# First attention into feed-forward: order of the variance, buffers of the last weights, and the first gate and up products by 256 tokens

## The chip, the cores and the metric

The kernel runs on one core of one Trainium2 chip. Its engines are TensorE (PE in the profile, with PEld for its weight loads), VectorE (DVE), ScalarE (ACT), GpSimd (POOL) and SyncE (SP), which issues the DMAs. The metric is the device time of one execution in microseconds; of each kernel the median of some runs is compared. One execution is taken with the profiler, and the rows below are of that one.

## What is computed

Activations x of 8 batches of 128 tokens and width 512 pass four layers in fp32, each added to its input. The first two matter here:

```python
x = x + _L0_xattn_ref(_layernorm(x, axis=-1), ctx_4096, mask_BxSxS2_bk0, ...)
x = x + _L0_ffn_ref(_layernorm(x, axis=-1), ...)
x = x + _L1_xattn_ref(_layernorm(x, axis=-1), ctx_4096, ctx_4096, mask_1x1xSxS2_bk0, ...)
x = x + _L1_ffn_ref(_layernorm(x, axis=-1), ...)
```

```python
# first attention: 32 heads of 128
h_q, h_k, h_v = x @ w_q.T, key_value_states @ w_k.T, key_value_states @ w_v.T
score = softmax(h_q h_k^T + position_bias, masked)
out = (score h_v) @ w_out.T
# feed-forward: 1376 inner rows
gate = jax.nn.silu(x @ w_gate.T + b_gate)
up = x @ w_up.T + b_up
return (gate * up) @ w_down.T + b_down
```

## The kernel before, in words

The code is written in phases, `cross_attention_phase`, `ffn_phase`, a grouped attention and a last phase. Each phase gives one function per engine, and an engine runs the functions of the phases one behind the other. The order on each engine is written out by hand; semaphores join the engines, and there is no scheduler. The residual `resid` stays in SBUF as 8 blocks of 128 tokens, one for each batch.

**Products.** fp32 precision comes from three matmuls: `product` (lines 50 to 54) takes both operands as a rounded part (`_hi`) and the rest (`_lo`) and sums lo x hi, hi x lo and hi x hi in PSUM (lines 55, 56, 57 of the profile). So each weight goes through three steps: SP loads it into a raw buffer (`rawA`, `rawB`, `rawV`, `rawO`), ACT copies it rounded into `wt?_hi`, and POOL subtracts to `wt?_lo`. There are four such buffers, A, B, V and O, and all phases share them. SP loads a raw buffer again once both halves are split (`w_hi`, `w_lo` counted), and ACT overwrites `_hi` once PE has run the last product that read it (`proj_ready`).

**First attention.** 16 pairs of heads; for each, PE makes q and k of head a (weights A), the output product of the pair before (weights O), the values (V), and q and k of head b (B). The last pair, `body(PAIRS - 1, False, True)`, runs `output(g)` for the pair before at its end. Behind it the last two heads are finished in the tail: `first_head(b)` and `output_part(b, h)` give the output of batch b in bank b % 4. DVE adds each bank into `resid` (L810, `output_batch`).

**The norm between the layers** (class `Norm`), block by block: DVE takes statistics (L165) and `mean_and_variance` (L169, here M); POOL makes three small steps, `factors` (L176, L178, L181); ACT writes `normed` (L197, two buffers, so block b waits for the turning of block b-2); PE turns it with four transpositions into one of banks 4 to 7 (`turn`, L206); ACT copies the bank rounded into `xT_hi` (`high`, L215), DVE subtracts to `xT_lo` (`low`, L220). On ACT `high(b-2)` stands behind `normalise(b)`. On DVE `low(b-3)` stands between the statistics and the variance of block b. PE turns block b-3 behind output batch b; blocks 5 to 7 are turned inside the first products of the feed-forward. POOL then adds a bias row to all eight blocks of `resid` (`add_row`, L190).

**Feed-forward.** 10 chunks of 128 inner rows and one of 96. `gate_up(c, par, n)`: n = 0, 1 are gate, 2, 3 are up; n % 2 is the half of the 1024 tokens. Each is 12 matmuls of 512 columns into bank n. The gate and up weights stand in A and B by turns, the down weights in V and O. ACT computes Silu (L1215), DVE the product with up (L1251, `hidden`), ACT and POOL split it, and PE runs the down product one chunk later (L55 to L57 with `f_hid`), which DVE adds to `resid` (L1239). In chunk 0 (`first`) PE waits for four turned blocks (`lo_ready`), runs gate of half 0, turns block 5, runs up of half 0, turns 6 and 7, and runs half 1.

**Early weights** (class `Early`): the first weights of a phase are loaded and split by the phase before. Before, these are gate and up of chunk 0 (A) and down of chunk 0 (V). `split_hi` stands in ACT's tail of the attention, `split_lo` on POOL between the last output weights and the factors.

**The front.** SP loads the halves of the first key weights, the context, x in four parts of two blocks, and the first V weights between parts 1 and 2. PE warms up, computes the first keys, and then by turns turns two blocks of scaled x (L512) and computes a group of values.

## Time and profile before

| | us |
|---|---|
| runs: median (lowest to highest of 3) | 1712.2 (1711.76 to 1714.85) |
| the profiled execution | 1711.17 |
| its span | 1709.4 |
| PE busy | 1666.9 (98%), 9420 matmuls |
| PE weight loads busy | 1446.9 (85%) |
| DVE busy | 863.2 (50%) |
| ACT busy | 664.3 (39%) |
| POOL busy | 690.8 (40%) |

The page cuts the span into 40 slices. PE is busy for 9 tenths or more of each but three: the first (8), the one from 855 to 897 (7) and the last (7). The chain that ended last lies on PE for 93% of the span. So the other engines matter where PE waits for them, and the waits and the timeline of those places are what is to be read. Matmuls overlap: the time from start to start is the cost of one in a row of them, and the duration shown is longer.

### The profile page before, as it was taken

What the parts mean: (1) busy time and instruction counts of PE and PEld (TensorE: products, weight loads), DVE (VectorE), ACT (ScalarE), POOL (GpSimd) and SP (SyncE); (2) the same over time, 40 slices, a digit from 0 to 9 for tenths busy, and PEclk for the clock granted to TensorE, in tenths of its full rate; (3) what the DMA queues carried; (4) which work ended last, traced back from release to release, by engine and by line L of the source; (5) the groups of instructions that cost most, each with busy time, mean ns of one, the idle gap of its engine ahead of it and who ended that gap; (6) DMA issues with size and microseconds to landing.
All of it is one profiled execution on the core that took longest, in us unless ns stands there. A gap on an engine that the chain in (4) does not pass through costs nothing.

```text
span 1709.4 us, 26201 instructions
## 1 busy us (share of the span) xinstructions
PE 1666.9 (98%) x9420; PEld 1446.9 (85%) x9420; DVE 863.2 (50%) x1430; ACT 664.3 (39%) x1789; POOL 690.8 (40%) x505
## 2 busy tenths in 40 slices
PE   8999999999999999999979999999999999999997
PEld 7888888888888888888857887878888788888875
DVE  5543344433444334443443435766657556765673
ACT  6432233322333223332242222566546546554551
POOL 4622343223432234322254343554435435453442
PEclk9999999999999999999999999999999999999998
DMA  5110110101101011010001111110011110100101
GB/s 205 53 52 28 52 52 25 52 28 52 52 25 52 28 52 52 25 52 28 20 25 56 50 38 41 51 49 25 32 43 39 44 38 31 43 27 26 50 13 49
DMA packets 30898, 74.99 MB, mean 44 GB/s; under 512 B 5776, under 2 KB 10256, under 8 KB 30832
## 3 DMA queue, kind: packets, MB, share of 16 engines
q1 hardware_dynamic: 30832, 74.10, 12.8%
q8 instruction: 43, 0.70, 0.2%
q14 instruction: 23, 0.19, 0.0%
HBM read 71.99 MB, written 2.10 MB: 43 GB/s over the span
## 4 chain that ended last, share of the span: by engine, by line
PE 93%; POOL 2%; DVE 2%; ACT 1%; issue 1%; DMA 1%; SPq 0%; DVEq 0%; ACTq 0%; POOLq 0%
PE banks L55 27%; PE banks L57 26%; PE banks L56 26%; PE banks L469 3%; PE banks L452 3%; PE banks L1515 3%; PE banks L461 2%; PE banks L1522 1%; DMA rawV<-in_x_wV 1%; PE banks L206 0%; ACT xT_hi L215 0%; POOL rstd L178 0%; DVE resid L1239 0%; PE banks L512 0%; DVE xT_lo L220 0%
## 5 line engine op out<-in xcount | busy, mean ns | idle before, releaser
L937 POOL TENSOR_TENSOR x_probs<-x_probs,x_inv 128x512 f32<-128x512 f32 x64 | 66.6, 1041 | 462.2 <-DVE x_inv L778 462.2
L1946 POOL TENSOR_TENSOR g_swapped<-g_swapped,rawB 128x512 f32<-128x512 f32 x80 | 103.7, 1299 | 181.8 <-ACT g_swapped L1653 181.7
L631 ACT COPY x_pT<-banks 128x512 f32<-128x512 f32 x64 | 37.5, 587 | 336.0 <-PE banks L461 336.0
L55 PE MATMUL banks<-wtV_hi,cT_lo 128*128 128x256 f32 x512 | 145.3, 284 | 0.0
L57 PE MATMUL banks<-wtV_hi,cT_hi 128*128 128x256 f32 x512 | 144.9, 283 | 0.0
L56 PE MATMUL banks<-wtV_lo,cT_hi 128*128 128x256 f32 x512 | 144.8, 283 | 0.0
L786 DVE COPY x_k<-banks 128x512 f32<-128x512 f32 x60 | 41.5, 692 | 135.6 <-PE banks L57 135.6
L786 DVE COPY x_v<-banks 128x512 f32<-128x512 f32 x60 | 41.5, 691 | 127.7 <-PE banks L57 127.7
L55 PE MATMUL banks<-wtV_hi,g_att_lo 128*128 128x512 f32 x256 | 105.0, 410 | 0.0
L623 ACT ACTIVATE x_probs<-x_probs,x_top 128x128 f32<-128x128 f32 x256 | 99.3, 392 | 13.0 <-DVE x_top L769 13.0
L55 PE MATMUL banks<-wtO_hi,x_att_lo 128*128 128x512 f32 x256 | 103.3, 404 | 0.0
L55 PE MATMUL banks<-xT_hi,wtO_lo 128*128 128x512 f32 x256 | 102.9, 402 | 0.0
L810 DVE TENSOR_TENSOR resid<-banks,resid 128x512 f32<-128x512 f32 x128 | 84.0, 685 | 36.6 <-PE banks L57 36.6
L57 PE MATMUL banks<-wtO_hi,x_att_hi 128*128 128x512 f32 x256 | 101.0, 394 | 0.0
L57 PE MATMUL banks<-wtV_hi,g_att_hi 128*128 128x512 f32 x256 | 100.7, 393 | 0.0
L1786 DVE TENSOR_TENSOR g_turned_by<-banks,rawB 128x512 f32<-128x512 f32 x80 | 55.2, 690 | 89.7 <-ACT g_swapped L1653 89.4
L56 PE MATMUL banks<-wtV_lo,g_att_hi 128*128 128x512 f32 x256 | 100.3, 392 | 0.0
L57 PE MATMUL banks<-xT_hi,wtO_hi 128*128 128x512 f32 x256 | 100.0, 391 | 0.0
L56 PE MATMUL banks<-wtO_lo,x_att_hi 128*128 128x512 f32 x256 | 100.0, 391 | 0.0
L56 PE MATMUL banks<-xT_lo,wtO_hi 128*128 128x512 f32 x256 | 100.0, 391 | 0.0
L56 PEld LDWEIGHTS banks<-wtV_lo,cT_hi 128*128 128x128 f32 x512 | 98.2, 192 | 0.7
L55 PEld LDWEIGHTS banks<-wtV_hi,cT_lo 128*128 128x128 f32 x512 | 98.2, 192 | 0.5
(232 smaller groups left out, 4866.6 us busy)
## 6 DMA issues: line engine op xcount, KB each, us to landing
rawV<-in_x_wV SPq DMA_DIRECT2D x16, 512.0 KB, 3.2
rawO<-in_x_wO SPq DMA_DIRECT2D x16, 512.0 KB, 3.9
rawO<-in_g_wQ SPq DMA_DIRECT2D x16, 512.0 KB, 3.2
rawV<-in_g_wO SPq DMA_DIRECT2D x16, 512.0 KB, 3.2
rawA<-in_x_wA SPq DMA_DIRECT2D x15, 512.0 KB, 4.6
rawB<-in_x_wB SPq DMA_DIRECT2D x15, 512.0 KB, 3.2
rawA<-in_f_gu SPq DMA_DIRECT2D x5, 512.0 KB, 3.3
rawB<-in_f_gu SPq DMA_DIRECT2D x5, 512.0 KB, 3.3
```

The source lines that it names most:

```text
L55: pe.matmul(out, w[1], x[0], start=start, stop=False)
L56: pe.matmul(out, w[0], x[1], start=False, stop=False)
L57: return pe.matmul(out, w[0], x[0], start=False, stop=stop)
L452: mm = pe.matmul(banks[:, SCORE_BANK + j, tok(i)], q[:, tok(b)], k_[:, slot, tok(b)], start=True, stop=True)
L469: mm = pe.matmul(banks[:, TURN_BANK + j, tok(i)], v[:, b, tok(slot)], pT[:, j, tok(i)], start=True, stop=True)
L623: e = nc.scalar.activation(probs[:, b, :], probs[:, b, :], ACT.Exp, bias=top[:, b:b + 1], accum_out=total[:, b:b + 1])
L786: dve.tensor_copy(dst, banks[:, bank, :]).then_inc(proj_free, 1)
L810: dve.tensor_tensor(resid[:, b, :], banks[:, b % PROJ_BANKS, :], resid[:, b, :], ALU.add)\
L937: pool.tensor_tensor(probs[:, part, :], probs[:, part, :], rows, ALU.mult).then_inc(probs_ready, 1)
L1515: mm = pe.matmul(banks[:, QUARTER_BANK + j, tok(t)], q[:, h, tok(b)], k_[:, tok(b)], start=True, stop=True)
L1786: dve.tensor_tensor(out, bank, wide(cos), ALU.mult).then_inc(proj_free, 1)
L1946: pool.tensor_tensor(part, part, sin[:, :].unsqueeze(1).to_broadcast([P, HB, P]), ALU.mult)\
```

## The change

Five things are done.

1. At the front, SP loads the first V weights ahead of the second part of x, and PE waits for the split V weights behind the first two turned blocks, not ahead of them.
2. The output weights of the last pair are split from `rawO` into `wtV` (`last_output_weights`), as soon as the last values are computed, and the tail reads `wtV`.
3. `Early` covers chunks 0 and 1 of the feed-forward: gate and up in A and B, down in V and O. A is split within the last pair, B behind the last exponentials, V behind the norm, O in chunk 0. SP loads B and O as part of `Early.load`; `raw_split` is gone. ACT runs one element of Silu behind the last exponentials (`load_table`), so that the table of Silu is loaded there.
4. DVE takes M(b) ahead of low(b-3).
5. Gate and up of chunk 0 are done in parts of 256 tokens (`gate_up_part`), each when its two blocks are turned. POOL spreads the eight row adds: two among the factors, three behind the V split, three in chunk 0.

```diff
@@ cross_attention_phase, sync @@
+            load("V", 0, True)
             x_load(1)
-            load("V", 0, True)
@@ tensor, start @@
-                pe.wait_ge(w_hi["V"], 1)
-                pe.wait_ge(w_lo["V"], 1)
                 for n in range(4):
                     turn_x(2 * n)
                     turn_x(2 * n + 1)
+                    if n == 0:
+                        pe.wait_ge(w_hi["V"], 1)
+                        pe.wait_ge(w_lo["V"], 1)
                     values_of(n, V0 + n)
...
@@ scalar @@
+            def last_output_weights():
+                act.wait_ge(raw_in["O"], DMA * PAIRS)
+                act.wait_ge(proj_ready, seq_v(PAIRS - 1, 3) + 1)
+                nc.scalar.copy(wt[LAST_O][0][:, :], raw["O"][:, :]).then_inc(w_hi["O"], 1)
...
                     weights("O", g, seq_out(g, 7))
+                else:
+                    after.split_hi(act, "A", (proj_ready, seq_a(g, 3) + 1))
                 probs_turned(a, 0)
                 probs_turned(a, 1)
+                if last:
+                    last_output_weights()
...
             exps(tail, 1)
-            used = {"A": (proj_ready, seq_a(PAIRS - 1, 3) + 1), "V": (proj_ready, seq_v(PAIRS - 1, 3) + 1)}
-            weights("O", PAIRS - 1, seq_out(PAIRS - 1, 7))
+            core.load_table(ACT.Silu)
+            after.split_hi(act, "B", (proj_ready, seq_b(PAIRS - 1, 3) + 1))
+            act.wait_ge(proj_ready, seq_out(PAIRS - 1, 7) + 1)
...
-            after.split_hi(act, used)
             for b in range(B + 2):
...
+            after.split_hi(act, "V", (proj_ready, seq_out(PAIRS, 7) + 1))
@@ vector @@
                 norm.statistics(dve, b)
+                norm.mean_and_variance(dve, b)
                 if b >= 3:
                     norm.low(dve, b - 3)
-                norm.mean_and_variance(dve, b)
@@ gpsimd @@
-            weights("O", PAIRS - 1)
-            after.split_lo(pool)
+            after.split_lo(pool, "B")
             for b in range(B):
                 norm.factors(pool, b)
+                if b >= B - 2:
+                    norm.add_row(pool, b - (B - 2))
+            after.split_lo(pool, "V")
+            for b in range(2, 5):
+                norm.add_row(pool, b)
@@ ffn_phase, tensor @@
+            def gate_up_part(n, t):
+
+                which, half = n // 2, n % 2
+                at = half * HALF + t * 2 * P
+                for k in range(DC):
+                    w_at = (which * DC + k) * P
+                    mm = product(pe, banks[:, n, t * 2 * P:(t + 1) * 2 * P], [w[:, w_at:w_at + P] for w in gu[0]],
+                                 [s[:, k, at:at + 2 * P] for s in xT], k == 0, k == DC - 1)
+                if t == 1:
+                    mm.then_inc(proj_ready, 1)
...
@@ ffn_phase, scalar, chunk 0, behind both Silu @@
+                if isinstance(c, int) and c == 0:
+                    weights_early.split_hi(act, "O", before.hooks["used_output"])
@@ ffn_phase, gpsimd, chunk 0 @@
                     pool.tensor_tensor(hid[1][0:m, par, cut], hidden[0:m, par, cut], f32(hid[0][0:m, par, cut]),
                                        ALU.subtract).then_inc(hid_lo, 1)
+                    if isinstance(c, int) and c == 0:
+                        before.norm.add_row(pool, 5 + half)
+                if isinstance(c, int) and c == 0:
+                    before.norm.add_row(pool, B - 1)
+                    weights_early.split_lo(pool, "O")
```

The order in the built programs shows the three places that the prediction speaks of. The line numbers of the changed kernel are a few higher. PE at the front: `centred` is the scaled x that is turned, the 256 wide products are values. Before:

```order
L57 MATMUL banks<-cT_hi,wtB_hi 128x512
L512 MATMUL banks<-ident,s_centred 128x128 [waits x_w_loV,s_x_scaled,x_w_hiV,s_ident_in]
L512 MATMUL banks<-ident,s_centred 128x128 x3
L512 MATMUL banks<-ident,s_centred 128x128 [waits s_x_scaled]
L512 MATMUL banks<-ident,s_centred 128x128 x3
L55 MATMUL banks<-wtV_hi,cT_lo 128x256 [waits x_proj_free]
```

Changed:

```order
L57 MATMUL banks<-cT_hi,wtB_hi 128x512
L516 MATMUL banks<-ident,s_centred 128x128 [waits s_x_scaled,s_ident_in]
L516 MATMUL banks<-ident,s_centred 128x128 x3
L516 MATMUL banks<-ident,s_centred 128x128 [waits s_x_scaled]
L516 MATMUL banks<-ident,s_centred 128x128 x3
L55 MATMUL banks<-wtV_hi,cT_lo 128x256 [waits x_proj_free,x_w_loV,x_w_hiV]
```

The wait for the V weights has moved behind the eight transpositions.

DVE in the norm of blocks 3 and 4 (BN_AGGR is M). Before:

```order
L165 BN_STATS stats<-resid 128x6 [waits x_proj_free]
L220 TENSOR_TENSOR xT_lo<-banks,xT_hi 128x4x128 [waits n1_hi_ready]
L169 BN_AGGR moments<-stats 128x2 [waits n1_stats_done]
L810 TENSOR_TENSOR resid<-banks,resid 128x512 [waits x_proj_ready]
L165 BN_STATS stats<-resid 128x6 [waits x_proj_free]
```

Changed:

```order
L168 BN_STATS stats<-resid 128x6 [waits x_proj_free]
L172 BN_AGGR moments<-stats 128x2 [waits n1_stats_done]
L223 TENSOR_TENSOR xT_lo<-banks,xT_hi 128x4x128 [waits n1_hi_ready]
L824 TENSOR_TENSOR resid<-banks,resid 128x512 [waits x_proj_ready]
L168 BN_STATS stats<-resid 128x6 [waits x_proj_free]
```

M and the low half have changed places in each block from 3 on.

POOL from the last probabilities on. Before:

```order
L937 TENSOR_TENSOR x_probs<-x_probs,x_inv 128x512 [waits x_inv_ready] x2
L923 TENSOR_TENSOR wtO_lo<-rawO,wtO_hi 128x1024 [waits x_w_hiO]
L131 TENSOR_TENSOR wtA_lo<-rawA,wtA_hi 128x1024 [waits f_w_higu]
L131 TENSOR_TENSOR wtV_lo<-rawV,wtV_hi 128x512 [waits f_w_hidown]
L176 TENSOR_SCALAR var_eps<-moments 128x1 [waits n1_moments_done]
```

Changed:

```order
L134 TENSOR_TENSOR wtA_lo<-rawA,wtA_hi 128x1024 [waits f_w_higu]
L1028 TENSOR_TENSOR wtV_lo<-rawO,wtV_hi 128x1024 [waits x_w_hiO]
L951 TENSOR_TENSOR x_probs<-x_probs,x_inv 128x512 [waits x_inv_ready] x2
L134 TENSOR_TENSOR wtB_lo<-rawB,wtB_hi 128x1024 [waits f_w_higu]
L179 TENSOR_SCALAR var_eps<-moments 128x1 [waits n1_moments_done]
```

Two splits have gone ahead of the last probabilities, the B split follows them, and the V split stands behind the factors.

## Rows read from the trace of the kernel before

**Rows 1.** Waits of PE, whole span: us in total, times, longest.

```profile
PE banks L55 <- DVE xT_lo L220: 8.9, 3, 4.1
```

**Rows 2.** Timeline of PE, border: start, us, instruction [idle before <- releaser].

```profile
869.25 0.66 PE L206 MATMUL banks<-ident,normed 128*128 128x128 f32 x4 [4.04 <-ACT normed L197]
...
883.50 0.77 PE L55 MATMUL banks<-xT_hi,wtA_lo 128*128 128x512 f32 x1 [4.07 <-DVE xT_lo L220]
...
901.01 0.47 PE L55 MATMUL banks<-xT_hi,wtB_lo 128*128 128x512 f32 x1 [1.49 <-issue]
...
912.01 0.39 PE L55 MATMUL banks<-wtV_hi,f_hid_lo 128*128 128x512 f32 x1
```

**Rows 3.** Windows: length, busy (count) of PE, PEld, DVE, ACT, POOL, clock, DMA.

```profile
870.00:875.00 5.00, 5.00 (x21) 4.03 (x21) 2.05 (x4) 2.34 (x4) 1.87 (x5) 0.68 0.00 0
```

**Rows 4.** Timeline of DVE in the norm.

```profile
864.63 0.18 DVE L169 BATCH_NORM_AGGREGATE moments<-stats 128x2 f32<-128x6 f32 x1
...
868.46 0.69 DVE L165 BATCH_NORM_STATS2 stats<-resid 128x6 f32<-128x512 f32 x1
872.33 0.69 DVE L220 TENSOR_TENSOR xT_lo<-banks,xT_hi 128x512 fp32r<-128x512 f32 x1 [3.17 <-ACT xT_hi L215]
872.94 0.17 DVE L169 BATCH_NORM_AGGREGATE moments<-stats 128x2 f32<-128x6 f32 x1
...
876.38 0.17 DVE L169 BATCH_NORM_AGGREGATE moments<-stats 128x2 f32<-128x6 f32 x1
```

**Rows 5.** Timeline of ACT, tail of the attention and norm.

```profile
854.09 1.04 ACT L643 CAST wtO_hi<-rawO 128x1024 fp32r<-128x1024 f32 x1 [7.46 <-PE banks L57]
...
868.38 0.81 ACT L197 ACTIVATE normed<-resid,shift,rstd 128x512 f32<-128x512 f32 x1 [4.54 <-POOL shift L181]
...
871.02 0.81 ACT L197 ACTIVATE normed<-resid,shift,rstd 128x512 f32<-128x512 f32 x1 [0.50 <-POOL shift L181]
871.74 0.56 ACT L215 CAST xT_hi<-banks 128x512 fp32r<-128x512 f32 x1
874.46 0.81 ACT L197 ACTIVATE normed<-resid,shift,rstd 128x512 f32<-128x512 f32 x1 [2.16 <-POOL shift L181]
...
892.84 1.28 ACT L1215 ACT_TABLE_LOAD   x1
```

**Rows 6.** Timeline of POOL: a split at the front, and the border.

```profile
11.93 1.81 POOL L941 TENSOR_TENSOR wtB_lo<-rawB,wtB_hi 128x512 fp32r<-128x512 f32 x1 [6.57 <-ACT wtB_hi L647]
...
865.74 1.27 POOL L131 TENSOR_TENSOR wtV_lo<-rawV,wtV_hi 128x512 fp32r<-128x512 f32 x1
...
888.16 9.99 POOL L190 TENSOR_TENSOR resid<-resid,row 128x512 f32<-128x512 f32 x8
898.54 2.37 POOL L1266 TENSOR_TENSOR wtB_lo<-rawB,wtB_hi 128x1024 fp32r<-128x1024 f32 x1 [0.39 <-ACT wtB_hi L1201]
```

**Rows 7.** Timeline of PE at the front.

```profile
21.20 1.06 PE L512 MATMUL banks<-ident,s_centred 128*128 128x128 f32 x8 [1.23 <-POOL wtV_lo L923]
22.02 0.36 PE L55 MATMUL banks<-wtV_hi,cT_lo 128*128 128x256 f32 x1
...
24.98 1.04 PE L512 MATMUL banks<-ident,s_centred 128*128 128x128 f32 x8
```

**Rows 8.** Timelines of DVE, ACT and POOL at the front.

```profile
15.89 1.29 DVE L821 BATCH_NORM_STATS2 stats<-resid 128x6 f32<-128x512 f32 x2 [0.47 <-DMA resid<-in_x]
...
17.23 1.06 ACT L643 CAST wtV_hi<-rawV 128x1024 fp32r<-128x1024 f32 x1 [5.37 <-DMA rawV<-in_x_wV]
...
18.36 2.58 POOL L923 TENSOR_TENSOR wtV_lo<-rawV,wtV_hi 128x1024 fp32r<-128x1024 f32 x1 [2.36 <-ACT wtV_hi L643]
...
19.14 1.34 ACT L667 ACTIVATE s_centred<-s_centred,s_scale 128x512 f32<-128x512 f32 x2
```

**Rows 9.** Timeline of PE in the last phase, behind its second such wait.

```profile
1701.64 0.47 PE L55 MATMUL banks<-wtA_hi,xT_lo 128*128 128x512 f32 x1 [2.09 <-DVE resid L2127]
...
1702.65 0.63 PE L56 MATMUL banks<-wtA_lo,xT_hi 128*128 128x512 f32 x1
```

More of the change, by code:

```diff
@@ L1007, in body, with last_output_weights @@
                 bias(a + 1, 1)
+                if last:
+                    after.split_lo(pool, "A")
+                    last_output_weights()
+            def last_output_weights():
+                pool.wait_ge(w_hi["O"], PAIRS)
+                pool.tensor_tensor(wt[LAST_O][1][:, :], raw["O"][:, :], f32(wt[LAST_O][0][:, :]), ALU.subtract)\
+                    .then_inc(w_lo["O"], 1)
             start()
@@ L1046, in ffn_phase @@
         bias_in = [sem(f"f_bias_in{par}") for par in range(2)]
-        gu_in = [weights_early.raw_in["gu"], sem("f_gu_in1")]
-        d_in = [weights_early.raw_in["down"], sem("f_d_in1")]
+        gu_in = [weights_early.raw_in["gu", n] for n in range(2)]
+        d_in = [weights_early.raw_in["down", n] for n in range(2)]
         gu_hi, gu_lo = weights_early.w_hi["gu"], weights_early.w_lo["gu"]
@@ L1229, in scalar @@
                     "A": (proj_ready, seq_gu(FULL, 3) + 1)}
-            after.split_hi(act, used)
+            for kind in "BAO":
+                after.split_hi(act, kind, used[kind])
         def vector(dve):
@@ L1273, in body @@
                 m = rows(c)
-                if not isinstance(c, int) or c < FULL:
+                if not isinstance(c, int) or 0 < c < FULL:
                     weights(c + 1, 1 - par)
@@ L1280, in body @@
                                        ALU.subtract).then_inc(hid_lo, 1)
-            for b in range(B):
-                before.norm.add_row(pool, b)
+                    if isinstance(c, int) and c == 0:
[3 more added lines that the diff above has]
+                    weights_early.split_lo(pool, "O")
             loop(pool, body)
-            after.split_lo(pool, ("B", "A"))
+            after.split_lo(pool, "B")
+            after.split_lo(pool, "A")
         return Phase(sync, tensor, scalar, vector, gpsimd, norm, last_down=last_down, gates_done=gates_done,
```

115 lines of the change are left out of this document (60 added, 55 removed).

## The prediction

> **What bounds the kernel now.** I read the waits of PE first, since PE is busy for 98% of the span and nearly everything that ends late is a matmul. Of its waits one line leads: 8.9 us for `xT_lo` in three waits [rows 1]. The timeline of PE puts the longest of them in one place with others, the border between the first attention and the feed-forward: 4.04 us before the first transposition of `normed` at 869.25, 4.07 us before the first gate matmul at 883.50, 1.49 us at 901.01 [rows 2]. The reader is to see in those rows that from 901.01 on no idle time is marked: the 48 gate and up matmuls of chunk 1 run from there to 912.01, 0.229 us each. So 901.01 is the moment that counts; what makes it earlier makes the end earlier, as the feed-forward loop behind it is bound by PE. Two stretches also run at a lower clock: after the 4.04 us wait the granted clock was 0.68 over 5 us [rows 3], that is partly at 1.2 GHz and not at 2.4.
>
> Why is PE late? The DVE rows show a chain. Token block b is added, its statistics are taken, and `mean_and_variance` (M) follows. From b = 3 on the low half of block b-3 stands ahead of M(b). M(3) began at 872.94 though its statistics began at 868.46, because DVE waited 3.17 us for `xT_hi` [rows 4]. M(3) is what GpSimd needs for the factors, and ACT for `normed(3)` at 874.46, 1.52 us after M(3) [rows 4, 5]. ACT's `high(b-2)` stands behind `normed(b)`, the low half behind that: a circle of 3.44 us per block (872.94 to 876.38). The start of the chain is late too: M(0) ran at 864.63, but `normed(0)` only at 868.38, since GpSimd was splitting weights until 867.01 [rows 4 to 6].
>
> **The front of the program.** PE waits 1.23 us at 21.20 for `wtV_lo`, ahead of transpositions that don't read it [rows 7]. The wait now stands behind the first eight transposition rows. These need the scaled x, which ACT made from 19.14 to 20.5, as it had been held by `rawV` until 17.23 [rows 8]. The V load changes places with the second x load: V landed at 17.23 and x at 15.89, 1.34 apart, so V should land at about 15.9 and x at 17.2. Then `wtV_hi` is done at 16.95, `wtV_lo` (2.58) at 19.6, the scaled x at 19.2, and PE, free at 19.97, goes on without a wait. The later x costs nothing: it puts DVE's centred blocks 2 and 3 at about 20.0, and ACT reads them only behind its first two `xT_hi` copies, near 21.7. If V lands as late as before, PE waits behind the transpositions for what is left, and 0.8 us (the eight transpositions, 21.20 to 22.02) are hidden anyway. Gain **0.8 to 1.4, taken 1.2**.
>
> **The border, step by step** (in times of before, the gain at the front left aside).
> (a) Weights. The A split moves from 862.27 to about 821, the B split behind the last exponentials (848), both on idle engines. The last output weights go to buffer V, split at about 836 to 840 instead of 854 to 857.6. That alone gives nothing: PE had `wtO_lo` when its turn came. What it gives is that GpSimd is free at 864.63. The Silu table load (1.28 us) goes to 846.6, from where ACT sat idle 7.46 us [rows 5]. The V split of the down weights goes behind the norm.
> (b) `normed(0)` starts 1.52 after M(0): 864.63 + 1.52 = 866.15, not 868.38. The first transposition, 0.87 after it before, starts at 867.02, not 869.25. This is 2.2 us less wait for PE.
> (c) The circle. With M(b) ahead of low(b-3), DVE needs per block low 0.60 (872.33 to 872.94), add 0.69, statistics 0.73 and M 0.10: 2.12 us, the last three being the 1.52 by which M followed M while no low half stood between. The other limit is ACT: low(b-3) can start 1.52 + 0.72 + 0.60 = 2.84 after M(b-1) (factors, `normed`, `xT_hi`; 871.02 to 871.74 to 872.33, [rows 4, 5]). So low(b-3) starts at the later of M(b) + 0.10 and M(b-1) + 2.84, and M(b+1) comes 2.02 after that. From M(2) 867.67 (864.63 + 2 x 1.52) and M(3) 869.19 (868.46 + 0.73): low(0) 870.51, M(4) 872.53, low(1) 872.63, M(5) 874.65, low(2) 875.37, M(6) 877.39, low(3) 877.49, M(7) 879.51, low(4) 880.23. That is 2.4 us per block in the mean where it was 3.44.
> (d) GpSimd now adds the bias row of block 0 between factors(6) and factors(7): 1.25 us (eight took 9.99, [rows 6]). It ends at 880.15, so factors(7) starts 0.4 late, `normed(7)` at 881.45, low(5) at 882.8, low(6) at 883.4.
> (e) PE. Batches 4 to 7 end at 874.0 and the transposition of block 4 follows `normed(4)` at 874.92. Then gate and up for 256 tokens: 12 matmuls of 256 columns at 0.123 each (24 from 22.02 to 24.98, [rows 7]), 1.45 us a part, against 2.75 for a whole group. Parts (0,0) and (2,0) end at 878.2, block 5 is turned, parts (0,1) and (2,1) end at 881.4, block 6 is turned, PE waits for low(5) until 883.5, part (1,0), block 7, part (3,0) end at 886.75; low(7) ends at 886.9; the last two parts end at 889.9. The eight parts cost 96 x 0.123 - 48 x 0.229 = 0.8 us more than the four groups.
> (f) Chunk 1 had waited 1.49 us for `wtB_lo`, split from 898.54 behind the eight rows [rows 2, 6]. It is now long there. Chunk 1 starts at 889.9 instead of 901.01: **11.1 us**.
> (g) What is late next. GpSimd has still to do, from 886.7: the V split 1.27, six row adds of 1.25, two hidden low halves of 1.27 and the O split 1.29: 12.6 us, to 899.3. The down matmuls of chunk 0 come at 889.9 + 11.0 = 900.9 and need the second hidden low half (about 895.5); DVE's hidden product of chunk 1 needs the eighth row (898.0) and could start at 898.3 anyway. Split A for chunk 2 ends at 901.7, wanted at 906.4. All of it fits, with 0.3 us at the tightest and about 5 us before PE would feel it. On SP the bias of chunk 0 is now queued behind the O load (about 840), wanted at 886; the V load of chunk 2 waits for the V split, wanted 17 us later. Both cost nothing.
>
> At (d) stands the one price that may be larger. A GpSimd split of 512 columns took 1.81 us at 11.93 with DVE busy beside it, and 1.27 at 865.74 with less of that [rows 6]; the row adds could stretch alike, 1.25 to 1.8, which puts 0.5 us on low(5) and on the sum. The Trainium skill, GPSIMD Engine Reference, section Key points, says that GpSimd shares its SBUF interfaces with VectorE and contends with VectorE instructions that have two SBUF inputs. At 11.93 VectorE ran just such a subtraction; the adds and low halves of the border read one operand from PSUM, so by that rule the 0.5 us would not come.
>
> **Sum.** 1.2 + 11.1 = 12.3 us. The profiled execution took 1711.17 us (span 1709.4), the median of the three runs is 1712.2, 1.0 above it. So 1698.9 for that execution and **1699.9** as a median.
>
> **Rivals.** *The clock falls once more.* PE still idles 1.8, 0.7 and 1.7 us within 19 us. At 1701.64 a wait of 2.09 us was followed by a few matmuls at full rate and, from 1702.65, by the long ones of 0.63 us [rows 9]; the granted clock there went to the lower level, 1.2 GHz. Before 874 this is hidden under DVE's chain; at 883.5 it costs up to 12 x 0.123, some 1.5 to 3 us over the parts that follow: 1702. Later waits (the first attention scores of the grouped phase, the last norm) may meet the clock in another phase too, 1.5 us either way.
> *The circle does not shorten* (the change doesn't do what it says): low(b-3) keeps waiting for `xT_hi` behind `normed(b)`. Against it is the 2.84 above. With 3.44 per block over blocks 4 to 7, 4 x 1.0 comes back, with its share in the parts 5 us: 1704.9.
> *Given back in chunk 1*: PE arrives early and GpSimd's backlog of (g) is late. With the 1.81/1.27 stretch on all of it the second low half comes at about 899.4, still before 900.9, and the eighth row at 903, where DVE's adds start 2 us late: 2 us, 1702.
> *Slower*: the same backlog, one mechanism. Every us by which the eighth row add ends after about 903 passes to DVE's adds, the four down banks and PE. It decides from some 16 us more, that is GpSimd instructions 2.3 times as long; then 1716. The largest stretch that a row shows is 1.4.
>
> **Chances.** Forecast 0.70, clock 0.15, circle 0.05, given back 0.06, nothing left 0.02, slower 0.02. About 0.2% (3.4 us) is what can be told from no change: faster 0.96, same 0.02, slower 0.02. The range runs from 1697.0 (1.4 at the front, 11.6 in the border, 1.5 for later waits that meet a better clock, and the 0.4 us by which the fastest run of before lies under its median) to 1705.5, which takes in the circle.
>
> **What would show it.** No wait at the first transposition of `centred`, first V matmul near 20.8. The first `normed` 1.5 us behind the first M; M to M 2.1 to 2.7 apart; low(b-3) right behind M(b); the wait of PE before the first transposition below 2.2 us; chunk 1's first gate matmul 11 us earlier against the last output batch, with no wait for `wtB_lo`; the Silu table load in ACT's gap near 846; no mark of idle in PE between chunk 1 and the end of chunk 2. Wrong would be: M to M at 3.4, PE waiting for `hid_lo` or the banks of the down product in chunk 1, a second low clock stretch after 880, or a grouped phase longer than before.

## The result: 7.0 us faster, where 12.3 were forecast

| | kernel before | changed kernel |
|---|---|---|
| median, us (9 runs each) | 1713.92 | 1707.61 |
| lowest to highest, us | 1711.76 to 1715.86 | 1700.85 to 1708.89 |
| ratio to before, 95% interval | | 0.9959 [0.9949, 0.9969], 7.0 us (5.3 to 8.7) |
| profiled execution, us (span) | 1711.17 (1709.4) | 1703.37 (1701.6) |

The sign was right, the time was not: 1707.61 lies above the forecast 1699.9 and above the range that ended at 1705.5. The medians alone differ by 6.3 us, the ratio gives 7.0. So some 5 us of the forecast gain are missing, and the profile has to say where.

The first look is at the waits of PE again, over the whole span. Columns: us in total, times, longest.

```profile
PE banks L55 <- DVE resid L2174: 7.2, 4, 2.8
PE banks L55 <- DVE xT_lo L223: 4.6, 2, 3.2
...
PE banks L209 <- ACT normed L200: 2.9, 4, 1.8
PE banks L55 <- DVE resid L1854: 1.5, 1, 1.5
```

The wait for the low half fell from 8.9 us in three [rows 1] to 4.6 in two, and its longest is now the one of the last phase. The border itself, from the timeline of PE (start, us, instruction, idle before it and its releaser):

```profile
855.86 0.30 PE L465 MATMUL banks<-ident,x_probs 128*128 128x128 f32 x1 [0.66 <-DVE x_att_lo L795]
...
866.52 0.66 PE L209 MATMUL banks<-ident,normed 128*128 128x128 f32 x4 [1.81 <-ACT normed L200]
...
874.45 0.66 PE L209 MATMUL banks<-ident,normed 128*128 128x128 f32 x4 [0.38 <-ACT normed L200]
...
883.12 0.38 PE L55 MATMUL banks<-xT_hi,wtA_lo 128*128 128x256 f32 x1 [1.39 <-DVE xT_lo L223]
...
889.63 0.40 PE L55 MATMUL banks<-xT_hi,wtB_lo 128*128 128x512 f32 x1
```

These answer to [rows 2]. The wait before the first transposition fell from 4.04 to 1.81 us. Behind it the kernel before waited 0.40 us at 878.78, 4.07 at 883.50, 1.65 at 893.79 and 1.49 at 901.01; the changed one waits 0.38 at 874.45 and 1.39 at 883.12. Chunk 1 starts at 889.63 instead of 901.01, with no wait. To measure the border apart from what lies ahead of it I take a fixed matmul, the first of the last eight `x_probs` transpositions; in the kernel before it stands here:

```profile
856.49 0.30 PE L461 MATMUL banks<-ident,x_probs 128*128 128x128 f32 x1 [0.71 <-DVE x_att_lo L781]
```

From it to chunk 1 the kernel before took 901.01 - 856.49 = 44.52 us, the changed one 889.63 - 855.86 = 33.77. **The border gave 10.75 us, where 11.1 were forecast.** Idle time in this stretch fell from 11.8 to 3.8 us. The 6.8 us at half the clock, one of whose two stretches is in [rows 3], fell to none. An estimate from these: 8.0 us of idle time and half of 6.8, less the 0.8 that the parts of 256 tokens cost, are 10.6. So the missing time is not in the border. The chain on DVE (below, the changed kernel) shows why it came out so close:

```profile
864.10 0.18 DVE L172 BATCH_NORM_AGGREGATE moments<-stats 128x2 f32<-128x6 f32 x1
...
868.66 0.18 DVE L172 BATCH_NORM_AGGREGATE moments<-stats 128x2 f32<-128x6 f32 x1
870.00 0.69 DVE L223 TENSOR_TENSOR xT_lo<-banks,xT_hi 128x512 fp32r<-128x512 f32 x1 [1.16 <-ACT xT_hi L218]
...
872.05 0.18 DVE L172 BATCH_NORM_AGGREGATE moments<-stats 128x2 f32<-128x6 f32 x1
872.15 0.66 DVE L223 TENSOR_TENSOR xT_lo<-banks,xT_hi 128x512 fp32r<-128x512 f32 x1
...
879.07 0.18 DVE L172 BATCH_NORM_AGGREGATE moments<-stats 128x2 f32<-128x6 f32 x1
```

M(3) is at 868.66 and M(7) at 879.07: 2.60 us a block in the mean, where the forecast list (869.19 to 879.51) had 2.58 and the kernel before 3.44 [rows 4].

The front looks even better than forecast. On PE there is no wait left:

```profile
18.98 0.39 PE L57 MATMUL banks<-cT_hi,wtB_hi 128*128 128x512 f32 x1
19.21 1.03 PE L516 MATMUL banks<-ident,s_centred 128*128 128x128 f32 x8
20.00 0.36 PE L55 MATMUL banks<-wtV_hi,cT_lo 128*128 128x256 f32 x1
```

The first V matmul stands at 20.00 instead of 22.02 [rows 7], 2.0 us earlier. Yet by the fixed matmul of the border (855.86 against 856.49) only 0.63 of that is left. From the first V matmul to it the kernel before took 834.47 us and the changed one 835.86, **1.4 us more in a stretch whose matmuls are the same**. More is lost behind the border: from chunk 1 to the first scores of the grouped phase 202.5 us instead of 201.5, and from there to the first matmul behind the grouped loop 255.9 instead of 253.5. With 0.2 more at the end these are the 5 us. Much of it is lost steadily, not at one place. Here is one piece of the first stretch, the 48 output matmuls of a pair of heads with the first matmul behind them, before and then changed:

```profile
443.46 0.48 PE L55 MATMUL banks<-wtO_hi,x_att_lo 128*128 128x512 f32 x1
...
454.55 0.28 PE L55 MATMUL banks<-wtV_hi,cT_lo 128*128 128x256 f32 x1
```

```profile
442.12 0.47 PE L55 MATMUL banks<-wtO_hi,x_att_lo 128*128 128x512 f32 x1
...
453.38 0.28 PE L55 MATMUL banks<-wtV_hi,cT_lo 128*128 128x256 f32 x1
```

The same 48 matmuls took 11.09 us and now take 11.26, without a wait between them. Worked out from their starts, matmuls of 512 columns that load `x_att`, `f_hid` or `g_att` stood 229.2, 228.9 and 230.6 ns apart and now 233.0, 233.0 and 233.4. Those that load the A and B weights in the cross attention became 1.0 to 1.1 ns faster. Of the slower kind there are some 1,780.

The only thing in the change that touches those three operands is the first line of the full diff. It stands in class `Core`, and the diff shown ahead of the prediction starts behind it:

```
+        self.unread = self.sb(ctx, "unread", [P, 1])
```

This tile, 4 bytes wide, the target of the Silu table load, is allocated ahead of all tiles of the phases. In the compiled program it takes 32 bytes, and every tile behind it has moved by 32: `x_att_hi` from 175168 to 175200. The prediction never costed that line.

### The profile page after: what moved, and what is told of

Its sections match the earlier page's. It is cut to its first block, busy times and chain, and to the rows that moved or that the text cites. A ratio compares the mean times of both kernels' runs of the same rounds, so it can differ in the third digit from the quotient of the medians.

```text
span 1701.6 us, 26299 instructions
## 1 busy us (share of the span) xinstructions
PE 1669.5 (98%) x9468; PEld 1448.2 (85%) x9468; DVE 865.6 (51%) x1430; ACT 664.7 (39%) x1790; POOL 690.8 (41%) x505
## 4 chain that ended last, share of the span: by engine, by line
PE 95%; DVE 2%; POOL 1%; ACT 1%; issue 1%; DMA 0%; DVEq 0%; ACTq 0%; POOLq 0%
PE banks L55 27%; PE banks L57 27%; PE banks L56 27%; PE banks L473 3%; PE banks L456 3%; PE banks L1562 3%; PE banks L465 2%; PE banks L1569 2%; PE banks L209 0%; DVE resid L1280 0%; ACT xT_hi L218 0%; POOL rstd L181 0%; PE banks L521 0%; DVE stats L168 0%; PE banks L516 0%
## 5 line engine op out<-in xcount | busy, mean ns | idle before, releaser
L57 PEld LDWEIGHTS banks<-wtV_hi,cT_hi 128*128 128x128 f32 x512 | 98.2, 192 | 0.0
L1699 ACT COPY g_swapped<-banks 64x512 f32<-64x512 f32 x80 | 46.7, 584 | 131.5 <-PE banks L57 122.8
L1987 POOL TENSOR_TENSOR g_probs<-g_probs,g_inv 128x512 f32<-128x512 f32 x64 | 67.6, 1079 | 72.2 <-DVE g_inv L1825 72.2
```

The lines of the kernel that those rows point to most:

```text
L57: return pe.matmul(out, w[0], x[0], start=False, stop=stop)
L1987: pool.tensor_tensor(probs[:, quarter(j), :], probs[:, quarter(j), :], rows, ALU.mult)\
```

## The experiments

Rival theories for the missing 5 us: **A**, the address of the operand that is loaded sets the matmuls' pace; **B**, the pace belongs to the execution; **D**, the clock, whose falls come at other waits. Two more come up in the expectations: **C**, the address together with the place of the instructions, and **E**, another tile that moved along. Besides these, the parts of the border were to be told apart. "Interval" below is the 95% interval of the ratio to the kernel before, run beside it on the same chip.

### The changed kernel again, and three tests of addresses

c1_after_again is the changed kernel as it is. The next three differ in this alone (25, 1 and 9 elements; in c3_before_96 the tile is new, is named `pad` and nobody writes it):

```
-        self.unread = self.sb(ctx, "unread", [P, 1])
+        self.unread = self.sb(ctx, "unread", [P, 25])
```

```
         self.row = self.sb(ctx, "row", [P, D])
+        self.pad = self.sb(ctx, "pad", [P, 1])
```

> The changed kernel unchanged, to see its spread beside the next kernels on one chip. What it has to settle: in the two traces at hand the border is 10.8 us shorter and the front 2.0, and 5 us of that are missing in the span. They fall away steadily, not at one place: matmuls of 512 columns whose loaded operand is x_att, f_hid or g_att start 233 ns apart in the changed kernel and 229 before, those on other operands are as before. Theory A (addresses): the new 4-byte tile unread pushes every tile behind it 32 bytes on, and matmuls that load their operand from these tiles got slower; then this pace is seen again in this kernel's trace, to the nanosecond. Theory B (the execution): it is a property of one execution or of the phase of the clock; then the pace of these groups differs from the first trace's, and the time lies anywhere in 1700 to 1709. Both: about 1706, ratio to the kernel before 0.996.

> The changed kernel with the tile unread 100 bytes wide instead of 4, so that all tiles behind it start 64 bytes past a multiple of 128 again, as in the kernel before, instead of 96; nothing else differs. Theory A: the slower pace goes (about 1760 matmuls of 512 columns that load x_att, f_hid or g_att, by some 3 to 4 ns each, 5.4 us by the groups of the two traces, less 1 us that other groups lose again): some 4 to 5 us faster than the changed kernel, 1702, ratio to before 0.993, and the output matmuls start 226, 229 and 232 ns apart in turn as before. Theory B: the same as the changed kernel within 1 us.

> The kernel before with a 4-byte tile that nobody uses at the place of unread, so that the tiles behind it start 96 bytes past a multiple of 128; no instruction differs. Theory A: 4 to 5 us slower than before (ratio 1.0026), with 233 ns in the groups that load x_att, f_hid and g_att. Theory B: no difference (ratio 1.000).

> The changed kernel with unread 36 bytes wide, so that the tiles behind it start at a multiple of 128. Theory A with a rule of distance (the nearer to a boundary of 128 the better): at least as fast as with 64, up to 4 us faster (226.5 ns in all output matmuls, 1760 times 2.7 ns more). Theory A with another pattern: anywhere within 5 us of the changed kernel. Theory B: the same as the changed kernel.

Measured (before: 1712.92):

| run | median, us | ratio, interval | `x_att_hi` at | 48 output matmuls, us |
|---|---|---|---|---|
| c1_after_again | 1707.92 | 0.9967 [0.9956, 0.9979] | 175200 | 11.26 |
| c2_after_64 | 1704.20 | 0.9947 [0.9929, 0.9965] | 175296 | 11.28 |
| c3_before_96 | 1719.32 | 1.0033 [1.0020, 1.0046] | 175200 | 11.28 |
| c4_after_0 | 1698.59 | 0.9913 [0.9899, 0.9926] | 175232 | 11.00 |

c3_before_96 decides against B. Not one instruction differs from the kernel before, a tile that nobody touches is new, and it is 5.7 us slower (3.4 to 7.9), with 233 ns in the three groups. And the pace of c1_after_again is that of the first trace to 0.1 ns in all three. c2_after_64 went against what A expected of it: its tiles again start 64 bytes past a multiple of 128, and the pace was 233.3. Its median fell all the same, which the pace can't explain. The clock can in part: its six runs are three of 1700.1 to 1701.6 us with a mean clock of 0.995 and three of 1706.8 to 1709.0 with 0.992 or 0.993. c4_after_0 shows that there is something to win beyond the old address: 227.2 ns, and 9.3 us less than the changed kernel beside it.

### The old addresses exactly, and the parts of the change

In c5_after_same the table load writes behind `ffn_bias`, into bytes that the allocation leaves unused, so that all tiles lie as in the kernel before:

```
-        self.ffn_bias = self.sb(ctx, "ffn_bias", [P, 2, 2])
+        self.ffn_bias = self.sb(ctx, "ffn_bias", [P, 3, 2])
+        self.unread = self.ffn_bias[:, 2, 0:1]
```

> The changed kernel, its table load writing into 8 unused bytes behind ffn_bias instead of a tile of its own: every tile lies at the address of the kernel before, no instruction more or less. The run with 96 + 4 bytes did not settle whether address decides, since its tiles started 64 bytes past a multiple of 128 too and its output matmuls were 233.3 ns apart all the same (but 128 bytes further on than in the kernel before). Theory A (the address itself decides): 229 ns in the groups that load x_att and f_hid, 230.6 in g_att's, as before; 4.7 us less than the changed kernel: about 1703, ratio to before 0.9935. Theory C (with this program any address but a multiple of 128 is slow, since where the instructions lie takes part): 233 ns in these groups, about 1707, ratio 0.996.

c6_front is the kernel before with the front of the change:

```
+            load("V", 0, True)
             x_load(1)
-            load("V", 0, True)
```

```
-                pe.wait_ge(w_hi["V"], 1)
-                pe.wait_ge(w_lo["V"], 1)
                 for n in range(4):
                     turn_x(2 * n)
                     turn_x(2 * n + 1)
+                    if n == 0:
+                        pe.wait_ge(w_hi["V"], 1)
+                        pe.wait_ge(w_lo["V"], 1)
                     values_of(n, V0 + n)
```

> The kernel before with the front alone: V weights loaded ahead of the second part of x, and TensorE's wait for them behind the first 8 transpositions. By the first trace of the changed kernel against before's the first transposition is 2.0 us earlier, but the starts of the changed kernel and of its two relatives are spread over 1.0 us there (19.21 to 20.21), and the two of the kernel before over 0.3, so the gain of the front is 1.0 to 1.6, as forecast 1.2. Theory of the prediction: 1.2 us, ratio 0.9993. Rival: all 2.0 us are the front's, ratio 0.9988. Second rival: nothing, because the wait moves to the first V matmul: ratio 1.000.

c7_no_parts, c9_low_first and c10_o_buffer are c5_after_same with one part taken back each: the parts of 256 tokens, the order on DVE, the buffer of the last output weights.

```
                 added(pe, 4)
-                pe.wait_ge(norm1.lo_ready, 2)
-                gate_up_part(0, 0)
+                pe.wait_ge(norm1.lo_ready, HB)
+                gate_up(0, 0, 0)
...
```

> The changed kernel at the addresses of the kernel before, but with the first gate and up over 512 columns again (the first waits for four low halves, all batches but the last turned ahead of the second pair); variance ahead of the low half and the last output weights in the value buffer stay. By the prediction's terms the parts save the wait for low(3) and for the last low half, less their own 0.8 us: the border is then 3 to 5 us longer than the changed kernel's. Rival: the variance order alone carries the gain and the parts cost more than they hide; then the border is as long or up to 1 us shorter.

```
                 norm.statistics(dve, b)
-                norm.mean_and_variance(dve, b)
                 if b >= 3:
                     norm.low(dve, b - 3)
+                norm.mean_and_variance(dve, b)
```

> The changed kernel at the addresses of the kernel before, with VectorE's order around a batch of the last output put back: low half of batch b-3 first, then mean and variance of batch b. By the prediction's circle a batch then waits for its variance behind the low half: matmul to matmul 3.4 us again instead of 2.4 over the last batches, so the border (first transposition of batch 7's scores to the first matmul of chunk 1, 33.75 us in every run of the changed kernel, 44.5 before) grows by 3 to 5 us, and the kernel stands near 1706. Rival: the circle is closed elsewhere (GpSimd's factors, ScalarE) and the order is worth under 1 us.

```
-        LAST_O = "V"
+        LAST_O = "O"
...
-                act.wait_ge(proj_ready, seq_v(PAIRS - 1, 3) + 1)
+                act.wait_ge(proj_ready, seq_out(PAIRS - 1, 7) + 1)
```

> The changed kernel at the addresses of the kernel before, with the last output weights in the output buffer again: their split on ScalarE and GpSimd waits for the last but one group's output matmuls, as before. The order and the parts stay. By the prediction the first output matmul no longer finds its weights in time: GpSimd's low split stands late, ahead of the first factors, and the border is 1 to 3 us longer. Rival: the weights were not what the end waited for; the border stays 33.75 within 0.3 and only the waits move.

Measured (before: 1714.52 beside the first three, 1714.06 beside the others). The border is the stretch defined above.

| run | median, us | ratio, interval | first V matmul | border, us |
|---|---|---|---|---|
| c5_after_same | 1702.70 | 0.9926 [0.9913, 0.9940] | 20.79 | 33.73 |
| c6_front | 1712.88 | 0.9990 [0.9980, 0.9999] | 20.02 | 44.52 |
| c7_no_parts | 1704.74 | 0.9945 [0.9930, 0.9961] | 20.82 | 36.25 |
| c9_low_first | 1708.46 | 0.9968 [0.9955, 0.9980] | 20.83 | 39.88 |
| c10_o_buffer | 1704.07 | 0.9948 [0.9931, 0.9964] | 21.51 | 33.69 |

**c5_after_same is the test of the whole case.** The same instructions as in the changed kernel, all tiles at their old addresses: 11.8 us less than before by the medians, 12.7 by the ratio (10.3 to 14.9), where the prediction said 12.3. Its output matmuls, 11.09 us for 48 again:

```profile
442.21 0.48 PE L55 MATMUL banks<-wtO_hi,x_att_lo 128*128 128x512 f32 x1
...
453.30 0.28 PE L55 MATMUL banks<-wtV_hi,cT_lo 128*128 128x256 f32 x1
```

The order on DVE is the dearest part: without it the border is 6.1 us longer. The rows of c9_low_first show the circle as the prediction read it from the kernel before, each M right behind a low half that waited, 3.44 us apart:

```profile
869.34 0.69 DVE L223 TENSOR_TENSOR xT_lo<-banks,xT_hi 128x512 fp32r<-128x512 f32 x1 [1.37 <-ACT xT_hi L218]
869.95 0.17 DVE L172 BATCH_NORM_AGGREGATE moments<-stats 128x2 f32<-128x6 f32 x1
872.78 0.69 DVE L223 TENSOR_TENSOR xT_lo<-banks,xT_hi 128x512 fp32r<-128x512 f32 x1 [1.35 <-ACT xT_hi L218]
873.39 0.17 DVE L172 BATCH_NORM_AGGREGATE moments<-stats 128x2 f32<-128x6 f32 x1
```

I had expected 3 to 5 us of it. The parts of 256 tokens are worth 2.5 us (I had expected 3 to 5), and the buffer of the last output weights nothing that its border shows (I had expected 1 to 3). By the ratio c10_o_buffer is 3.8 us behind c5_after_same, but they ran on two chips and their intervals overlap. On GpSimd in c10_o_buffer one sees why:

```profile
854.69 2.36 POOL L1025 TENSOR_TENSOR wtO_lo<-rawO,wtO_hi 128x1024 fp32r<-128x1024 f32 x1 [7.06 <-ACT wtO_hi L652]
857.00 2.39 POOL L134 TENSOR_TENSOR wtB_lo<-rawB,wtB_hi 128x1024 fp32r<-128x1024 f32 x1
864.41 0.22 POOL L179 TENSOR_SCALAR var_eps<-moments 128x1 f32<-128x1 f32 x1 [5.02 <-DVE moments L172]
```

The split stands late, as expected, and still 5.02 us of idle time follow it. What had held GpSimd in the kernel before was the feed-forward's A and V splits, and those are out of the way in all of these kernels. No run takes these early splits back alone. The parts above add up to 8.6 of the 10.75 us, and what is left is about the 2.2 us by which the wait before the first transposition shrank. That the splits gave it is read from the traces and not tested.

The front: the medians of c6_front give 1.6 us, with an interval of 0.2 to 3.4. The traces are the better measure. The first V matmul stood at 20.89 to 22.02 in the five traces without the new front (mean 21.48) and at 19.79 to 21.51 in the twelve with it (mean 20.61). So the front itself gives 0.9 (I had expected 1.0 to 1.6), and about half of the 2.0 us of the first trace is difference between executions. The wait of 1.23 us, from which the gain was priced, was the longest of the five without the new front; the others had 0.51 to 0.76.

### Which address it is

```
+        sb(ctx, "x_gap", [P, 1])
         att = pair(ctx, "x_att", [P, 2, TOK])
```

d1_gap_ahead is the kernel before with this unused tile; in d2_gap_behind it stands on the other side of `x_att`. d3_before_128 is c3_before_96 with 9 elements instead of 1. c11_after_256 and c12_after_160 are the changed kernel with `unread` 41 and 17 elements wide.

> The kernel before with an unused 4-byte tile directly ahead of x_att in the first phase alone: x_att_hi goes from 175168 to 175200, and the probabilities and masks behind it 32 bytes on; q, k, v and everything in the later phases stay. Theory A (the address of the operand that is loaded): 233 ns between the cross attention's output matmuls instead of 229.2, and 228.9 and 230.6 unchanged in the groups of f_hid and g_att; about 2.4 us more, 1716. Theory E (another tile that moved with it, such as q, k or v, or the later phases): 229.2 in all.

> The same unused tile directly behind x_att: x_att stays at 175168, the probabilities, pT, masks and the tiles of the norm move by 32 bytes. Theory A: 229.2 ns, and the time of the kernel before. Theory E: 233 ns, the address of x_att takes no part.

> The kernel before with an unused 36-byte tile, so that all phase tiles start at a multiple of 128, where the changed kernel's output matmuls were fastest. Theory A: 227.2 ns for x_att, 226.7 for f_hid, 228.8 for g_att, as in the changed kernel there: 768 times 2.0, 240 times 2.2 and 768 times 1.8 ns are 3.4 us less than before, 1710.5, ratio 0.998. Theory C (address and the place of the instructions together): another pace than in the changed kernel at the same addresses.

> The changed kernel with unread 164 bytes wide: x_att_hi and all tiles behind it 256 bytes past a multiple of 512. So far the output matmuls of the cross attention were 229.2 ns apart with 64 bytes past it, 233.0 with 96, 227.2 with 128, 233.3 with 192. Theory A1 (multiples of 128 are fast): 227.2 ns or less, 226.7 in f_hid's group. Theory A2 (the distance to some other tile decides, the further on the slower beyond 128): 233 ns.

> The same with unread 68 bytes wide: tiles 160 bytes past a multiple of 512, which is no multiple of 64. Theory A1: slow, 233 ns as with 96. Theory A2: 230 to 233 ns. If it is 227 ns, neither holds.

| run | median, us | ratio, interval | `x_att_hi` at | ns between starts: x_att, f_hid, g_att |
|---|---|---|---|---|
| d1_gap_ahead | 1716.27 | 1.0021 [1.0005, 1.0036] | 175200 | 233.2, 228.9, 230.6 |
| d2_gap_behind | 1711.76 | 0.9994 [0.9981, 1.0008] | 175168 | 229.2, 228.9, 230.7 |
| d3_before_128 | 1709.13 | 0.9976 [0.9965, 0.9986] | 175232 | 227.2, 226.7, 228.8 |
| c11_after_256 | 1704.37 | 0.9953 [0.9936, 0.9970] | 175360 | 232.6, 232.8, 232.0 |
| c12_after_160 | 1702.09 | 0.9932 [0.9912, 0.9952] | 175264 | 233.1, 233.1, 233.1 |

The timelines of PE, d1_gap_ahead first and d2_gap_behind second:

```profile
443.70 0.48 PE L55 MATMUL banks<-wtO_hi,x_att_lo 128*128 128x512 f32 x1
...
454.98 0.28 PE L55 MATMUL banks<-wtV_hi,cT_lo 128*128 128x256 f32 x1
```

```profile
442.57 0.48 PE L55 MATMUL banks<-wtO_hi,x_att_lo 128*128 128x512 f32 x1
...
453.66 0.28 PE L55 MATMUL banks<-wtV_hi,cT_lo 128*128 128x256 f32 x1
```

11.28 against 11.09 us. With the gap ahead of it `x_att` is slow, with the gap behind it is not, and the operands of the other phases, which did not move, kept their pace both times. **Theory A stands: it is the address of the operand itself.** d3_before_128 shows that the kernel before would have gained as well, 3.8 us by the medians (3.4 expected). Its pace is that of c4_after_0, another program at the same addresses, which speaks against Theory C; d2_gap_behind does so against Theory E. Which addresses are fast stays open. 175168 and 175232 are, 175200, 175264, 175296 and 175360 are not, and neither form of A that I had written down (multiples of 128 fast, or slower with the distance) fits all six.

### Waits that lower the clock

The falls of the clock were the prediction's first rival. At the border they cost nothing: 5 us windows over it in the changed kernel (length, busy time and count of PE, PEld, DVE, ACT, POOL, then the granted clock) show the full clock, where it had been 0.68 [rows 3]. Later it does fall.

```profile
864.00:869.00 5.00, 3.19 (x19) 2.39 (x18) 4.60 (x11) 1.96 (x3) 3.24 (x10) 1.00 0.00 0
869.00:874.00 5.00, 5.00 (x27) 3.83 (x25) 3.90 (x7) 2.67 (x5) 2.01 (x6) 1.00 0.00 0
1098.00:1101.00 3.00, 3.00 (x15) 3.00 (x15) 2.02 (x2) 1.61 (x9) 0.81 (x1) 0.50 0.91 328
1115.00:1118.00 3.00, 3.00 (x14) 2.81 (x13) 2.90 (x6) 1.85 (x4) 0.00 (x0) 0.50 0.00 0
1658.00:1661.00 3.00, 3.00 (x8) 2.32 (x7) 0.78 (x2) 0.97 (x2) 1.82 (x4) 0.50 0.00 0
```

Each stretch at half the clock (1.2 GHz) stands behind a wait of PE. In c1_after_again, the same program, the clock did fall at the border, behind the same wait of 1.81 us:

```profile
866.00:871.00 5.00, 4.07 (x15) 3.38 (x16) 3.68 (x8) 2.91 (x4) 3.17 (x10) 0.66 0.00 0
```

Its border still took 33.75 us (856.27 to 890.02), against 33.77 without the fall. The fall was hidden under DVE's chain, as the prediction said of falls before 874. c8_busy is c4_after_0 with matmuls in these waits whose result nobody reads:

```
+            def busy(bank, n):
+                for _ in range(n):
+                    pe.matmul(banks[:, bank, :], cT[0][:, 0, 0:P], cT[0][:, 0, 0:HALF], start=True, stop=True)
...
+                busy(2, 12)
+            if b >= 5:
+                before.hooks["outputs_added"](pe)
+                busy(0, 10 if b == 5 else 7)
             pe.wait_ge(norm.lo_ready, b + 1)
```

> The changed kernel with its tiles at a multiple of 128 (1698.6 in the first call), and matmuls whose result nobody reads put into the waits of TensorE at the start of the grouped phase (15 and 12 of them) and in the last phase (12, 10, 7, 7), into a bank that is free there. They leave each wait's end where it was. Theory D (each fall of the granted clock costs 1.3 to 1.6 us, and where it falls is set by when these waits come): no stretch at the low clock after 1090 but the one at the exit of the grouped loop, five stretches less, 6 to 7 us less: 1692, ratio 0.9875, and a smaller spread. Rival: the clock falls all the same, or the work in the waits delays the matmuls behind them: 1698 or more.

Measured: 1691.23 us (1689.88 to 1694.94; before 1714.52), ratio 0.9869 [0.9854, 0.9884], mean clock 1.000 in the profiled execution where c4_after_0 had 0.991. That is 7.4 us under c4_after_0 by the medians, on another chip, and 7.5 by the ratios. 1692 was expected. The fall that was expected to stay, at the exit of the grouped loop, did not come either; the wait there was 1.84 us. The last waits of the last phase, in the changed kernel and in c8_busy:

```profile
1681.22 0.50 PE L55 MATMUL banks<-wtA_hi,xT_lo 128*128 128x512 f32 x1 [2.85 <-DVE resid L2174]
...
1688.32 0.75 PE L55 MATMUL banks<-wtA_hi,xT_lo 128*128 128x512 f32 x1 [2.09 <-DVE resid L2174]
...
1695.41 0.47 PE L55 MATMUL banks<-wtA_hi,xT_lo 128*128 128x512 f32 x1 [2.09 <-DVE resid L2174]
```

```profile
1671.12 0.47 PE L55 MATMUL banks<-wtA_hi,xT_lo 128*128 128x512 f32 x1 [0.53 <-DVE resid L2195]
...
1676.65 0.47 PE L55 MATMUL banks<-wtA_hi,xT_lo 128*128 128x512 f32 x1 [0.47 <-DVE resid L2195]
...
1682.19 0.47 PE L55 MATMUL banks<-wtA_hi,xT_lo 128*128 128x512 f32 x1 [0.47 <-DVE resid L2195]
```

A block took 7.10 us with a fall in it and 5.53 without: one fall costs 1.6 us here. The added matmuls are not what shortens the block. In c10_o_buffer, which has none, one block kept the full clock and took 5.53 us too, with its wait of 2.09:

```profile
1681.25 0.47 PE L55 MATMUL banks<-wtA_hi,xT_lo 128*128 128x512 f32 x1 [2.85 <-DVE resid L2172]
...
1686.78 0.66 PE L55 MATMUL banks<-wtA_hi,xT_lo 128*128 128x512 f32 x1 [2.09 <-DVE resid L2172]
```

The 15 matmuls at the start of the grouped phase stand ahead of the first scores, where there is no wait, and not ahead of the second, where it is. They do no harm, as the later wait shrinks from 3.68 to 0.33 us by them. c8_busy is the fastest kernel of the study.

One more thing moves between executions of one program: the idle time of PE before its first matmul behind the grouped loop. Where it is short, up to 1.7 us, the profile mostly names an add on DVE as what ended it; where it is longer, nothing ("issue"). In the changed kernel's two traces (the later one c1_after_again):

```profile
1348.04 0.49 PE L55 MATMUL banks<-cT_hi,wtB_lo 128*128 128x512 f32 x1 [1.50 <-DVE resid L1854]
```

```profile
1351.20 0.49 PE L55 MATMUL banks<-cT_hi,wtB_lo 128*128 128x512 f32 x1 [3.20 <-issue]
1351.53 0.40 PE L56 MATMUL banks<-cT_lo,wtB_hi 128*128 128x512 f32 x1
1351.76 0.53 PE L57 MATMUL banks<-cT_hi,wtB_hi 128*128 128x512 f32 x1
1352.08 0.63 PE L55 MATMUL banks<-cT_hi,wtB_lo 128*128 128x512 f32 x1
```

1.7 us more of idle time, and the clock fell behind it: together 3.3 us between two executions of the same program, with 1.6 for the fall. This and the falls account for a part of the spread of the changed kernel, 1700.85 to 1708.89. How much is not shown: its mean clock was 0.993 in a run of 1704.3 us and 0.994 in one of 1708.89. A single trace can't rank kernels that differ by a few us.

## Why the prediction was wrong

By its own steps:

- **The front**, 1.2 forecast (0.8 to 1.4): 0.9 over all traces, inside its range. The wait at the transpositions is gone as said. ACT had V at 14.28 and not at 15.9.
- **(a), the weights.** The Silu table load went to 845.86 (846.6 forecast) and GpSimd was idle when M(0) came: right. That the last output weights in buffer V were what frees GpSimd was wrong; c10_o_buffer does without, with 5.02 us to spare.
- **(b)** `normed(0)` 1.52 after M(0), first transposition 0.87 later: 1.55 and 0.87 (864.10, 865.65, 866.52). Right.
- **(c), the circle:** 2.60 us a block, 2.58 in the list from M(3) to M(7); the "2.4 in the mean" comes out of that list only from M(2) on. The steps were 3.39, 2.11, 2.80 and 2.11 us. The sign "2.1 to 2.7 apart" was too narrow, also for the list itself, whose first step is 3.34. The mechanism was right, and c9_low_first shows that it was the cause: 3.44 come back with the old order, and 6.1 us in all, where the rival had priced 5.
- **(d)** The row add stands between factors(6) and factors(7) and took 1.29 us; low(5) began at 882.37, forecast 882.8 less the half microsecond by which everything was earlier. The stretch of 0.5 us did not come. The Trainium skill, GPSIMD Engine Reference, section Key points, names VectorE instructions with two SBUF inputs, or in a 2-port mode, as those with which GpSimd contends. The trace agrees: the add ran at 878.42, beside the statistics from 878.35 and the variance at 879.07, which have one input each. The adds and low halves of which the prediction spoke did not run beside it.
- **(e)** Waits of 1.81, 0.38 and 1.39 us where 1.8, 0.7 and 1.7 were forecast, no fall of the clock behind 883 until chunk 1. Right.
- **(f)** Chunk 1 at 889.63 without a wait for `wtB_lo`: 10.75 us instead of 11.1. The size was off by 0.35.
- **(g)** GpSimd's backlog ended at 899.01 (899.3 forecast), the eighth row at 897.75 (898.0); the stretch from chunk 1 to the first scores (1102.54 before, 1092.12 now) took 202.5 us against 201.5. The backlog is not to blame for that microsecond: c5_after_same has the same backlog and took 201.4, c3_before_96 has none and took 202.6. It is the address again.
- **The signs.** "A grouped phase longer than before" was named as a sign of being wrong, and it came: 255.9 us instead of 253.5 from the first scores to the first matmul behind the loop. The matmuls that load `g_att` cost some 2.2 us of it (768 of them, 2.8 ns each), and the trace has two falls of the clock there where the kernel before had one. The faster matmuls on weights gave a part back.

**The step that failed is the sum**, "1.2 + 11.1 = 12.3 us". It left one term of the change at nothing without naming it: the new tile `unread`, which moves `x_att`, `f_hid` and `g_att` by 32 bytes. By the address runs it is worth 5.7 us as a ratio (c3_before_96 against before), 6.4 us by the same medians, and 5.2 us between the medians of the changed kernel (c1_after_again, 1707.92) and c5_after_same (1702.70), on two chips. Taken off the 12.3 it leaves 5.9 to 7.1, and 7.0 were measured. No row of the trace of before could have priced it, but the line was in the full diff, and a bound "all matmuls of the phases a few per mille either way" would have opened the range.

Of the rivals none came true. The clock did not fall between 880 and 888 in any of the eight traces with the border of the changed kernel, the circle did shorten, chunk 1 gave nothing back. The prediction allowed 1.5 us either way for later waits that meet the clock in another phase. It was the right kind of term and too small: executions of the changed kernel differ by up to 8 us. The base had a share too: in the five comparisons since, the medians of before stood at 1712.9 to 1714.5, not at 1712.2. Of the 7.7 us between 1699.9 and 1707.61 this is 1.7. The lower end of the range is a slip of 0.3 us: its terms add up to 14.9 us, which gives 1697.3 and not 1697.0.

## What to carry to other kernels

Before you price a change of order, read what it allocates: a tile of 4 bytes ahead of others moves them all, and on this kernel, which TensorE bounds, that ate 5 to 6 us of a gain of 12. Put small new tiles last, or into bytes that the allocation leaves unused, and try two or three paddings; this kernel gained 3.8 us from an unused tile alone. Where TensorE has to wait a few microseconds anyway, matmuls into a free bank kept the clock up here and gave 7 us.

## What was not expected of the hardware

- The time between 512-column matmuls depends on the address of the operand that they load: 226.7 to 230.7 ns in two of the layouts tried and 232.0 to 233.4 in four, repeated to about 0.1 ns for the same layout on different chips. Matmuls that load weights, whose address never changed, still moved by up to a nanosecond when other tiles did (d2_gap_behind: 229.6 to 228.5 for those that load the B weights), so the address of the operand is not the whole of it. What the mechanism is was not tried.
- The same wait is followed by a fall of the clock in one execution and not in another. The 1.81 us at the border are one case, in two executions of one program (above). Behind the last wait of 2.09 us the changed kernel kept the full clock and c5_after_same did not (windows, the clock stands third from the end). A fall costs up to 1.6 us.

```profile
1696.00:1700.00 4.00, 2.42 (x11) 1.64 (x9) 0.69 (x1) 0.00 (x0) 0.00 (x0) 1.00 0.35 131
```

```profile
1696.00:1699.00 3.00, 2.80 (x7) 2.25 (x8) 0.65 (x2) 0.00 (x0) 0.00 (x0) 0.52 0.47 175
```

- Behind the grouped loop TensorE was idle for 1.5 to 3.6 us before its first matmul, differing between executions of one program (1.50 and 3.20). That the exit of the loop is the cause is inferred from the place; no run tested it.
